# Two inverse square roots moved from ScalarE and VectorE to GpSimd

**Trace summary.** One profiled execution on the slowest core, in us unless ns is written; L12 is line 12 of the kernel. 1 busy time (PEld: TensorE's weight loads), 2 busy tenths in 40 slices (PEclk: granted clock), 3 DMA queues, 4 the chain that ended last, 5 costly groups with the idle time before them and its releaser, 6 DMA issues.

```text
span 2594.0 us, 51930 instructions
## 1 busy us (share of the span) xinstructions
PE 2071.9 (80%) x15848; PEld 946.2 (36%) x15848; DVE 2397.0 (92%) x3881; ACT 2239.9 (86%) x2580; POOL 1580.2 (61%) x1450
## 2 busy tenths in 40 slices
PE   3777777687777777777777777768898999999779
PEld 3666666322222222222222222223444444444368
DVE  5999999699999999999999999988898999989767
ACT  2777777599999999999999999978888888888668
POOL 4466665699999999999999999921100111110145
PEclk9999999799999999999999999989999999999979
DMA  3011110244444444444444444479998999999541
GB/s 104 21 31 30 30 30 11 104 179 180 183 183 179 182 178 176 180 178 181 183 179 182 172 181 182 178 273 322 325 333 320 328 332 323 327 322 333 213 131 49
DMA packets 160646, 488.35 MB, mean 188 GB/s; under 512 B 19008, under 2 KB 44672, under 8 KB 160448
## 3 DMA queue, kind: packets, MB, share of 16 engines
q1 hardware_dynamic: 153296, 474.02, 49.2%
q0 software_dynamic: 4688, 12.83, 1.3%
q10 hardware_dynamic: 2592, 0.66, 0.1%
HBM read 252.32 MB, written 235.13 MB: 188 GB/s over the span
## 4 chain that ended last, share of the span: by engine, by line
ACT 35%; issue 21%; PE 16%; DVE 13%; DMA 10%; POOL 2%; ACTq 1%; DVEq 1%; SPq 0%
ACT YG L769 14%; ACT ARENA L758 13%; PE PSUM L1086 5%; PE PSUM L1029 5%; DMA STATS<-skew 4%; DMA skew<-HT 4%; DVE ARENA L1237 3%; ACT YG L758 3%; ACT ARENA L781 2%; DVE YG L1296 2%; DMA MN<-masks 2%; DVE SM L1388 1%; DVE mx L1251 1%; ACT YG L797 1%; ACT SM L820 1%
## 5 line engine op out<-in xcount | busy, mean ns | idle before, releaser
L613 POOL TENSOR_TENSOR ARENA<-HT 128x2048 f32<-128x2048 f32 x256 | 921.7, 3629 | 52.9 <-PE PSUM L1045 52.4
L1045 PE MATMUL PSUM<-ARENA,W1T 128*64 128x512 f32 x3072 | 724.8, 602 | 213.2 <-ACT YG L769 205.3
L758 ACT ACTIVATE ARENA<-ARENA 128x2048 f32<-128x2048 f32 x384 | 887.0, 2584 | 6.4 <-POOL ARENA L613 6.4
L1388 DVE BATCH_NORM_STATS2 SM<-PSUM 128x6 f32<-128x512 f32 x1024 | 645.7, 684 | 15.5 <-PE PSUM L1045 11.1
L769 ACT ACTIVATE YG<-PSUM 128x1024 f32<-128x1024 f32 x320 | 542.3, 1695 | 1.9 <-DMA kept<-YG 1.9
L1045 PEld LDWEIGHTS PSUM<-ARENA,W1T 128*64 128x64 f32 x3072 | 190.7, 136 | 741.4 <-issue 629.0
L1375 DVE TENSOR_TENSOR ARENA<-HT,PSUM 128x2048 f32<-128x2048 f32 x128 | 290.9, 2273 | 0.0
L1045 PE MATMUL PSUM<-YG,W1T 128*64 128x512 f32 x1024 | 245.7, 600 | 53.8 <-ACT YG L769 53.8
L758 ACT ACTIVATE YG<-YG 128x2048 f32<-128x2048 f32 x128 | 281.6, 2592 | 0.0
L635 POOL DMA_DIRECT2D skew<-HT x32 | 17.9, 559 | 428.1 <-ACT HT L829 428.1
L613 POOL TENSOR_TENSOR YG<-HT 128x2048 f32<-128x2048 f32 x64 | 231.8, 3622 | 0.0
(11 more groups left out here) (253 smaller groups left out, 4065.6 us busy)
## 6 DMA issues: line engine op xcount, KB each, us to landing
kept<-YG SPq DMA_DIRECT2D x416, 512.0 KB, 2.6
MN<-kept SPq DMA_DIRECT2D x224, 512.0 KB, 5.7
ARENA<-kept SPq DMA_DIRECT2D x192, 512.0 KB, 6.0
ARENA<-in_adj_dram SPq DMA_DIRECT2D x32, 256.0 KB, 2.8
STATS<-skew POOLq DMA_DIRECT2D x32, 256.0 KB, 6.5
resid<-YG SPq DMA_DIRECT2D x32, 128.0 KB, 1.7
masks<-MN SPq DMA_DIRECT2D x1, 4096.0 KB, 11.2
H<-masks SPq DMA_DIRECT2D x32, 128.0 KB, 4.8
```

Source lines behind the costliest of these rows:

```text
L613: pool.tensor_tensor(pairs(PD[k % RING]), ahead(b, k), here(b, k), ALU.subtract).then_inc(diff_pool, 1)
L758: act.activation(PD[k % RING], PD[k % RING], ACT.Abs).then_inc(abs_a, 1)
L1045: ins = pe.matmul(lane(phase, k)[half * MID:(half + 1) * MID, c * 512:(c + 1) * 512], W1T[:, :], split[:, 2 * c:2 * c + 2, half, :], start ...
L1388: ins = dve.bn_stats(BNS[:, k * 12 + i * 6:k * 12 + i * 6 + 6], lane(phase, k)[:, i * 512:(i + 1) * 512])
```

**Timings so far.**

| what | before |
|---|---|
| time, median of 3 runs | 2604.56 us (2596.31 to 2605.41) |
| profiled execution, its own time | 2595.96 us |
| its span | 2594.0 us |
| busy: PE, VectorE (DVE), ScalarE (ACT), GpSimd (POOL) | 80%, 92%, 86%, 61% |
| second pass, 2000 to 2090 us: PE, DVE, ACT, POOL busy, of 90 us | 81.10, 81.99, 75.81, 9.24 us |
| second pass, the same stretch: share of the DMA engines, rate | 0.93, 329 GB/s |
| table loads of ScalarE in the whole trace | 18, of 1283 ns each |

**Task.**

```python
D = jnp.abs(x[:, :, None, :] - x[:, None, :, :])
h = jnp.einsum('bijc,oc->bijo', D, W1) + b1
m = jnp.mean(h, axis=(0, 1, 2))
v = jnp.mean((h - m) ** 2, axis=(0, 1, 2))
h = (h - m) / jnp.sqrt(v + EPS) * g1 + be1        # first norm over all rows
h = _leaky(h)
s = jnp.einsum('bijo,uo->biju', h, W2)[..., 0] + b2[0]
s = jnp.where(A_init > 0, s, NEG)
A = jax.nn.softmax(s, axis=-1)
y = jnp.einsum('bij,bjc->bic', A, x) @ Wg.T + bg
mg = jnp.mean(y, axis=(0, 1))
vg = jnp.mean((y - mg) ** 2, axis=(0, 1))
y = (y - mg) / jnp.sqrt(vg + EPS) * gg + beg      # second norm over all rows
```

**Change tried.** The variance now goes straight to GpSimd, which adds epsilon, raises to the power -0.5 and makes one Newton step, six dependent instructions in a new helper, `inverse_root`. ScalarE's two square roots and VectorE's two additions of epsilon and two reciprocals are gone. After it ScalarE calls no square root anywhere.

```diff
--- before.py
+++ after.py
@@ -551,6 +551,16 @@
                 link(pool.tensor_tensor(RT[:, 2, :], mean, RSTD[:, b * T:(b + 1) * T], ALU.mult))
                 pool.tensor_scalar(NBIAS[:, b * T:(b + 1) * T], RT[:, 2, :], -1.0, 0.0, ALU.mult, ALU.add).then_inc(ready, 1)
 
+            def inverse_root(out, var, n):
+
+                pool.wait_ge(sd_ready, n)
+                link(pool.tensor_tensor(RT[:, 0, 0:1], var, CONST[:, 0, 0:1], ALU.add))
+                link(pool.tensor_tensor(RT[:, 1, 0:1], RT[:, 0, 0:1], CONST[:, 1, 0:1], ALU.pow))
+                link(pool.tensor_tensor(RT[:, 2, 0:1], RT[:, 1, 0:1], RT[:, 1, 0:1], ALU.mult))
+                link(pool.tensor_tensor(RT[:, 2, 0:1], RT[:, 2, 0:1], RT[:, 0, 0:1], ALU.mult))
+                link(pool.tensor_scalar(RT[:, 2, 0:1], RT[:, 2, 0:1], -0.5, 1.5, ALU.mult, ALU.add))
+                pool.tensor_tensor(out, RT[:, 1, 0:1], RT[:, 2, 0:1], ALU.mult).then_inc(sd_root, 1)
+
             def input_norm(i):
 
                 g = slice(i * (B // X_LOADS) * T, (i + 1) * (B // X_LOADS) * T)
@@ -620,6 +630,8 @@
                 pool.affine_select(out=fold, in_=fold, compare_op=ALU.not_equal, fill=1.0,
                                    base=off, pattern=[[-1, P]], channel_multiplier=1).then_inc(const_made, 1)
 
+            inverse_root(small[:, 12:13], small[:, 11:12], 1)
+
             def gathered(b):
 
                 wait(pool, yg_b, b)
@@ -639,6 +651,7 @@
                 wait(pool, own_b, b)
                 pool.dma_start(U[:, :, :], skew[:, :, :].rearrange("t p j -> p t j")).then_inc(u_in, 16)
             gathered(B - 1)
+            inverse_root(MV[:, 2:3], MV[:, 1:2], 2)
             for b in range(B):
                 row_norm(0, b, ag3, ln3)
 
@@ -771,8 +784,6 @@
             for k in range(STEPS - COPY_LAG, STEPS):
                 take_out(B - 1, (B - 1) % LANES, k)
 
-            act.wait_ge(sd_ready, 1)
-            act.activation(SCALE1, SCALE1, ACT.Sqrt).then_inc(sd_root, 1)
             act.wait_ge(consts_b, 1)
 
             def magnitude(b, u, q):
@@ -837,8 +848,6 @@
             for b in (B - 1, B):
                 for k in range(STEPS):
                     act_tail(b, k, 1)
-            act.wait_ge(sd_ready, 2)
-            act.activation(SCALEY, SCALEY, ACT.Sqrt).then_inc(sd_root, 1)
 
             act.wait_ge(bn_y, 1)
 
@@ -1422,10 +1431,8 @@
 
             chain(dve.tensor_scalar(sm[:, 8:10], PS[0][:, 0:2], 0.5 / B, None, ALU.mult))
             chain(dve.tensor_tensor(sm[:, 10:11], sm[:, 8:9], sm[:, 8:9], ALU.mult))
-            chain(dve.tensor_tensor(sm[:, 11:12], sm[:, 9:10], sm[:, 10:11], ALU.subtract))
-            dve.tensor_scalar(SCALE1, sm[:, 11:12], EPS, None, ALU.add).then_inc(sd_ready, 1)
+            dve.tensor_tensor(sm[:, 11:12], sm[:, 9:10], sm[:, 10:11], ALU.subtract).then_inc(sd_ready, 1)
             dve.wait_ge(sd_root, 1)
-            chain(dve.reciprocal(sm[:, 12:13], SCALE1))
             chain(dve.tensor_tensor(SCALE1, sm[:, 12:13], G1, ALU.mult))
 
             chain(dve.tensor_tensor(sm[:, 13:14], sm[:, 8:9], B1, ALU.add))
@@ -1548,10 +1555,8 @@
                     dve_tail(b, k)
             dve.wait_ge(by_b, B)
             chain(dve.tensor_copy(IDB, ident[:, :]))
-            chain(dve.bn_aggr(MV[:, 0:2], BY[:, :].rearrange("p (g k) -> p g k", k=6)))
-            dve.tensor_scalar(SCALEY, MV[:, 1:2], EPS, None, ALU.add).then_inc(sd_ready, 1)
+            dve.bn_aggr(MV[:, 0:2], BY[:, :].rearrange("p (g k) -> p g k", k=6)).then_inc(sd_ready, 1)
             dve.wait_ge(sd_root, 2)
-            chain(dve.reciprocal(MV[:, 2:3], SCALEY))
             chain(dve.tensor_tensor(SCALEY, MV[:, 2:3], GG, ALU.mult))
             chain(dve.tensor_tensor(MV[:, 3:4], MV[:, 0:1], SCALEY, ALU.mult))
             dve.tensor_tensor(SHIFTY, BEG, MV[:, 3:4], ALU.subtract).then_inc(bn_y, 1)
```

**Effect.** The kernel needs nearly the same time, 0.48% less.

| | before | after |
|---|---|---|
| median of 6 runs each | 2603.27 us (2596.31 to 2606.01) | 2589.88 us (2587.05 to 2594.0) |
| ratio of the times | | 0.9952, 95% interval 0.9936 to 0.9968 |
| profiled execution, its own time and span | 2595.96, 2594.0 us | 2587.05, 2584.9 us |
| table loads of ScalarE, whole trace | 18 | 1 |

The kernel became faster by 0.48%, 13.4 us between the medians, a little less than the 15 to 16 us that were forecast.

What follows compares the result with a forecast made beforehand. The prediction took the second pass's ring of scores through DRAM, with table loads in it, as the bound: 18 to 23 us off, 2 to 3 us back for roots, net 15 to 16 us, so 2587 us, range 2577 to 2599 us.

Steps and rivals of the forecast that it cites:

- the 14 loads go: Second-pass loop: each of its 14 turns begins with a 1283 ns table load, 18.0 us together; all were expected to go.
- they lie on the path and are paid in full: Second pass: each load stands right behind the wait for PE, not in idle time, so its whole length counts.
- the ring of the scores: Second pass: batches tied by scores out to DRAM, skewed rows back, softmax through PE, VectorE and ScalarE, then next scores.
- the sum for the loop is 18 to 23 us: Second-pass loop: 14 x 1.28 = 18 us off, at most 14 x 1.67 = 23 us.
- the 1.67 us: Second pass: gap between score sends 23.30 us apart with a load and 21.63 us without, a little over one load.
- this loss: Second pass: DMA engines busy over nine tenths; the scores' round trip may stretch and give part back; no size given.
- the roots cost 1.6 us each, and 2 to 3 us come back: Both roots: six GpSimd steps take about 2.27 us for 0.63 us; first on the path, second partly hidden behind mask reloads.

**Why the prediction was right in direction and a little too high.**

**Main cause.** The gain comes from the 14 table loads of 1283 ns that went out of the loop of the second pass, one per turn, each between TensorE's matmul and the ScalarE instruction that reads it. With a dead square root (one whose result nobody reads) put back between the passes, and the roots left on GpSimd, the loads return and the kernel takes 2603.94 us, 0.9994 of the time before. With the roots left on ScalarE and a dead exponential behind the first, the loads go and it takes 2590.21 us, as the change does (2589.88 us).

**That the 14 loads go: right.** The trace after has one table load in place of 18. The Trainium skill, "ScalarE activation tables: per-element evaluation and per-set limits", section "Table sets in the compiler and the runtime", says that the back end places the loads per block. The runs agree: one load per loop turn ahead of the first scale and shift, and none once the loop is entered with the exponentials' table.

**That they lie on the path and are paid in full: right, with more reason than was given.** The forecast put them into the ring of the scores: out to DRAM, skewed rows back, softmax, next scores. They are in it: over a load the trip through DRAM took 12.6 us of the 23.3 us from one send to the next, after the change 12.6 us of 22.0 us, and the rest fell from 10.7 to 9.4 us, which is the load. They stand in a second chain too, TensorE to ScalarE and back, that needs no DMA. With each 512 KB reload of a kept block in the second pass cut to 256 KB, a half turn (from one send of the scores to the next) takes 22.63 us with a load and 21.35 us without one; the difference, 1.28 us, is the load to the last digit. The Trainium skill, "ScalarE: Activation LUTs", section "What ACT_TABLE_LOAD costs", gives 1283 ns for the load and adds a drain of about 1380 ns, about 2.66 us for every switch. The first figure is this trace's; the second is not seen here, where the next instruction starts 1.30 us after the load does and the half turn grows by 1.28 us.

**That the sum for the loop is 18 to 23 us: the step that was off.** It took 14 times one load, or 14 times the 1.67 us by which two neighbouring half turns differed, and left the half turns without a load at their length. The loaded ones did give 19.6 us (median 23.31 to 22.04 us), but the others took 4.8 us back (21.35 to 21.86 us) and the end of the pass 1.2 us, so the pass won 13.6 us in the profiled executions. Before, a half turn without a load could run at 21.35 us, the length of the chain between TensorE and ScalarE, as its trip through DRAM took only 10.9 us; now the trip takes 12.4 to 12.6 us in every half turn and holds each at about 22.0 us. The two writes of the scores land after 4.8 and 5.3 us in the median where they took 3.9 and 4.8 us, with a DMA share of 0.95 in place of 0.93. That the DMA load makes the difference is shown: with the reloads halved and no table loads both kinds of half turn go to 21.35 us. The forecast named this loss as a possibility but put no number on it. Reading the 1.67 us between the two kinds of half turn as "the load and a little more" hid it: 21.63 us and 23.30 us had different limits, so their difference was no price, and that it came out near one load was luck. The 21.63 us was also no typical half turn: 10 of the 14 without a load lay at 21.34 to 21.35 us.

**That the roots cost 1.6 us each, and 2 to 3 us come back: each root right within a little, the sum too high.** Each is 1.38 us longer (0.82 to 2.20 us at the first, 1.68 to 3.06 us from the merged statistics to the scale at the second). The forecast had the second partly hidden behind the reload of the masks; in the trace it is hidden wholly: the chain that ends last runs through those reloads and not through the root. From the first of these reloads to the end it is 135.4 us in place of 135.3 us, though the root lies in this stretch. So 1.4 us came back.

**The forecast time.** 15 to 16 us were forecast, 13.4 us came between the medians, 0.48%. That is just within 0.5%, to which a chance of 0.34 had been given, against 0.62 for more. The two misses offset each other in part: the pass won 13.6 us where at least 18 us were put down, and the roots cost 1.4 us where 2 to 3 us were. The time named, 2587 us, was lower than this sum gives: 2604.56 us less 15 to 16 us is about 2589 us, and 2589.88 us was measured.

**What to carry to other kernels.**

Look in the groups of the profile for table loads whose count is a loop's count. The function that causes them may stand once, outside the loop; what matters is which table is loaded where the loop is entered and where it comes round, and here a dead exponential ahead of the loop removed them as well as moving the square root away did. When alternate turns of a loop differ in length, ask for each kind what ends it before taking the difference as a price: the shorter kind may have another limit, and lose time when the longer one gets shorter.

**What was not expected of the hardware.**

TensorE's clock falls in some turns of the loop. In the kernel before, two half turns (from one send of the scores to the next) right behind one with a table load took 22.9 us in place of 21.35 us. TensorE's timeline at one of them:

```profile
1964.35 2.86 PE L1029 MATMUL PSUM<-ARENA,W1T 128*64 128x512 f32 x8 [1.92 <-ACT ARENA L781]
```

and its granted clock from 1966 to 1968 us (the third figure from the end, 0.50 of full speed):

```profile
1966.00:1968.00 2.00, 2.00 (x8) 0.72 (x4) 0.20 (x1) 0.67 (x1) 0.04 (x1) 0.50 0.89 360
```

The same eight matmuls take 1.94 us in the other turns. Before the fall to 1.2 GHz TensorE had waited 1.92 us for ScalarE. It waits so long behind every load, and the clock falls after some of these waits; without a load the wait is 1.20 us, and no fall follows one of those. The half turns of 22.9 us are 2 of 14 in the kernel before, 7 of 14 in the changed kernel with the dead square root put back, 4 of 14 in the kernel before with each 512 KB reload cut to 256 KB, and none in the changed kernel, with full reloads or with halved ones. So a load of 1.28 us can cost 1.57 us more, now and then. In the profiled executions with halved reloads the 31 half turns together take 680.3 us with the table loads and 656.4 us without them, so they cost 23.9 us; 14 loads of 1.28 us and four falls of 1.57 us make 24.2 us.

The length of the wait alone does not decide. With the roots on ScalarE and the dead exponential the clock fell behind waits of 3.3, 2.2 and 2.9 us for the skewed rows, three times; in the changed kernel it did not fall behind such waits of 2.30 and 2.35 us.

The falls may also be why the kernel before scatters more. Its 16 executions beside the experiments took 2597.12 to 2616.05 us, the shortest at a mean granted clock of 0.978 and the longest at 0.970; the six of the changed kernel took 2587.05 to 2594.0 us at 0.975 to 0.979. The profiled execution of the kernel before, with a clock of 0.978 and 2595.96 us, is as fast as the fastest of the six timed for the result, so its two falls may be fewer than usual, and the part of the 13.4 us that comes from the clock is not known. No run holds the clock and keeps the loads, so this second part is read from the traces and not shown by an experiment of its own.
